# Quantised convolution and mixture of experts on eight cores: normalisation, gates and down projections moved between engines

## The chip, the cores and the metric

The kernel runs on the eight NeuronCores of one Trainium2 chip. Each core works on four of the 32 images, with no traffic between cores. The metric is the device time of the slowest core in microseconds (us), as the median of several executions. The engines of a core are called PE (TensorE, matmuls), DVE or VectorE, ACT or ScalarE, POOL or GpSimd, and SP or SyncE, which here only issues DMAs.

## The reference, cut

```
# layer 0: quantised 3x3 convolution, 64 -> 64 channels, 56x56, 32 images
ws  = max(mean(|w|), eps);       w = clip(round(w / ws), -1, 1) * ws
xs  = 127 / max(|x| over images and pixels, per channel)
x   = clip(round(x * xs), -128, 127) / xs
x   = conv(x, w) + bias
# layer 1: group norm (32 groups of 2 channels), then experts per pixel
xn    = (x - mu) * rsqrt(var + eps) * scale + bias;   t = xn as tokens x 64
probs = softmax(t @ Wg)                               # 8 experts
topw, topi = top_k(probs, 2);  topw /= sum(topw);  gates[t, topi] = topw
g = t @ w1[e] + b1;  u = t @ w3[e] + b3;  h = silu(g) * u
routed = sum_e gates[:, e] * (h @ w2[e] + b2[e])
shared = silu(t @ sw1 + sb1) * (t @ sw3 + sb3) @ sw2 + sb2
out    = x + routed + shared
```

## The kernel before, in words

The first 90 us read all 32 images to find the maximum of each channel. Then a core convolves its image 0 and half-way through it its image 1, and runs the experts image by image; the code calls the current image p (0 to 3) and the one being prepared n = p + 1. An image lies on 128 partitions as two halves of 64 channels (even and odd rows) with 1568 positions, cut into four tiles of 392.

An image's experts are 36 steps k: four steps for the shared expert (one per tile), then eight routed experts for tile 0, for tile 1 and so on. In a step PE makes g (`up_g`) and u (`up_u`), four fp32r matmuls each, as the weights are split into a high and a low part and both halves of the image have their tokens (`tok`, tiles toka and tokb, each with the high part on 64 partitions and the low part on the other 64). ACT makes s = silu(g) (`silu`), DVE h = (u + b) * s (`hidden`), PE the down projection of h into a bank `ye` (`down`, fp32), ACT evicts that with its bias (`expert_out`), and DVE or POOL multiplies it by the gate (`mix` on DVE, `gate` on POOL); POOL adds the product to the accumulator of the tile (`add`). g and u share three PSUM slots: u of step k waits for the silu of step k - 1, g of step k for h of step k - 2. There are two `ye` banks, and small matmuls (`aux`: group mean and variance, routing, logits, gate rows) borrow one of them, so a down projection that follows waits until ACT has copied the result out. There are twelve evicted outputs, `ye_sb`, and three products on DVE.

Beside the experts of image p, image n is prepared. All engines run in order, and the order is written by hand as the step at which each piece is issued (the tables AT_... for p > 0, FIRST_... for p = 0): statistics on DVE (`stats`, `aggregate`), group mean on PE, deviation on DVE, variance on PE, its power on POOL (`std`), gain and shift on DVE (`affine`), the normalised image xn on DVE (`apply`, two pieces), the tokens' high part on ACT (`t_high`, four activations), their low part on DVE (`t_low`, xn minus the high part, four instructions), routing and logits on PE, twelve small DVE instructions for the two best experts (`top2`), a tanh on ACT, seven for the gates (`gates`), and, at step 0 of the next image, the transpose of the gates on PE (`gate_rows`, gates split into a high and a low fp32r part). SP writes the gate rows to DRAM and loads them back broadcast to all partitions, one tile of 392 positions at a time, into two buffers that are used in turn. Image p + 2 is quantised on DVE (`quant`), rounded on ACT (`x_round`), and convolved at the end of image p (p = 0 and 1).

Down projections come in pairs at odd steps, those of steps k - 3 and k - 2, except in image 0's steps 2 to 13, where each step does that of step k - 2 (`downs`, BATCH_FROM = 14). In images 1 to 3 POOL multiplies the experts 2, 4, 6, 8 of each tile, in image 0 only 4 and 8 (`on_pool`). Products are made four steps after their step (LAG), in image 0 from step 17 on and then four in three steps (`mix_at`).

Of the kernel before, what the change touches and what calls it, by code (L numbers as in the profile page):

```python
# [83 lines left out]
NH = len(AT_APPLY)  # L84
# [30 lines left out]
def aux_before(p, k):  # L115

    return sum(at < (p, k) for at in AUX_AT.values())
# [17 lines left out]
def batched(p, k):  # L135

    return p > 0 or k >= BATCH_FROM
# [20 lines left out]
def on_pool(p, k):  # L158
    return k in POOL_STEPS and not in_tail(p, k) and (p > 0 or expert_of(k) % 4 == 0)
# [28 lines left out]
GN_LINKS = 2  # L188
TOP_LINKS = 17
# [3 lines left out]
def xn_parts(n, tiles):  # L193

    return tiles if n == 0 else TILES + NH * (n - 1) + -(-tiles * NH // TILES)

# [6 lines left out]
def conv_moe(nc, x, wT, w13, w2, wg, cb, gns, gnb, b13, b2, group, ident, fold, rev, out):  # L203
    ctx = ExitStack()
    with ctx:
# [25 lines left out]
        ident_r = sb("ident_r", [RB, RB], F32R)  # L231
# [34 lines left out]
        dev = sb("dev", [P, 1])  # L266
# [24 lines left out]
        gt_hi = sb("gt_hi", [RB, 2 * BLK, E], F32R)  # L291
        gt_lo = sb("gt_lo", [RB, 2 * BLK, E], F32R)
# [24 lines left out]
        def aux(n, what):  # L317

            p, k = AUX_AT[n, what]
            return ye[1 if p < 0 else (k + 1) % 2]  # L320
# [39 lines left out]
        gn_link = sem("gn_link")  # L360
# [30 lines left out]
        def product(p, k):  # L391

            return pprod if on_pool(p, k) else prod[routed(p, k).index((p, k)) % PROD_RING]

# [15 lines left out]
        def _(sp):  # L410
# [53 lines left out]

            load_oth(1)
# [4 lines left out]
            def body(p, par, prep, ahead):  # L470
                if ahead and p:

                    sp.wait_ge(x_used, XH * (p + 2))
                    load_x(p + 2)
                if p == 0:
                    store_gates(0, 0)
                    sp.wait_ge(gates_out, 16)
                    load_gates(0, 0, 0)
                    load_gates(0, 0, 1)
                store(p, 0)  # L480
                load_gates(p, par, 2)
                if ahead:
                    load_oth(p + 2)
                store(p, 1)
                load_gates(p, par, 3)
                store(p, 2)
                if prep:
                    store_gates(p + 1, 1 - par)

                    sp.wait_ge(gates_out, 16 * (p + 2))  # L490
                    load_gates(p + 1, 1 - par, 0)
                store(p, 3)
                if prep:
                    load_gates(p + 1, 1 - par, 1)
# [8 lines left out]
        def _(pool):  # L503
# [41 lines left out]

            pool.wait_ge(consts, N_CONST)
            std(0)
            std(1)

# [21 lines left out]

            def body(p, prep):
                for k in range(STEPS + LAG):
                    if k >= LAG and on_pool(p, k - LAG):
                        gate(p, k - LAG)
                    if k >= LAG + TILES and not in_tail(p, k - LAG):
                        add(p, k - LAG)
                    if p and prep and k == AT_RSTD:
                        std(p + 1)
# [5 lines left out]
        def _(act):  # L585
# [20 lines left out]
            def group_mean(n):  # L606
                act.wait_ge(aux_done, aux_use(n, "mean") + 1)
                act.activation(ngmean[:], aux(n, "mean")[:, 0:1], ACT.Copy, scale=-1.0).then_inc(aux_read, 1)

# [21 lines left out]
            def t_high(n, par, j, a):  # L631
# [6 lines left out]
                               scale=gain[half, 0:1], bias=shift_sb[half, 0:1]).then_inc(th_done, 1)  # L638

# [32 lines left out]
            act.activation(ident_r[:], ident_sb[:], ACT.Copy).then_inc(moe_w, 1)  # L672
# [56 lines left out]
            def body(p, par, prep, ahead):  # L729
                n, npar = p + 1, 1 - par  # L730
                at_high = AT_HIGH if p else FIRST_HIGH
# [5 lines left out]
                for k in range(STEPS):  # L737
# [4 lines left out]
                    if not batched(p, k):  # L742
                        for q, m in downs(p, k):
                            expert_out(q, m)
# [21 lines left out]
                    if ahead and k in AT_ROUND:  # L766
                        x_round(p + 2, AT_ROUND.index(k))
                    if batched(p, k):
                        for q, m in downs(p, k):
                            expert_out(q, m)  # L770
# [8 lines left out]
        def _(dve):  # L779
# [130 lines left out]
            def gn(n, j, ins):  # L910

                ins.then_inc(gn_link, 1)
                dve.wait_ge(gn_link, GN_LINKS * n + j + 1)

            def deviation(n):


                dve.wait_ge(mean_done, n + 1)
                dve.wait_ge(aux_read, aux_use(n, "mean") + 1)
                gn(n, 0, dve.tensor_tensor(dev[:], mv[:, 0:1], ngmean[:], ALU.add))  # L920
                dve.scalar_tensor_tensor(dev2[:], dev[:], dev[:, 0:1], mv[:, 1:2], ALU.mult, ALU.add
                                         ).then_inc(dev_done, 1)

            def affine(n):

                if n:

                    dve.wait_ge(th_done, tok_parts(n - 1, TILES, 1))
                dve.wait_ge(rstd_done, n + 1)
                gn(n, 1, dve.tensor_tensor(gain[:], rstd[:], gns_sb[:], ALU.mult))  # L930
# [3 lines left out]
            def apply(n, par, j):  # L934

                tiles = TILES // NH if n else 1
                part = slice(j * tiles * TN, (j + 1) * tiles * TN)
                if j == 0:

                    dve.wait_ge(affine_done, n + 1)  # L940
                    if n:

                        dve.wait_ge(tl_done, tok_parts(n - 1, TILES, 1))
                    else:

                        dve.wait_ge(q_done, XH * 2)
                dve.tensor_scalar(xn[:, part], x1[par][:, part], gain[:, 0:1], shift_sb[:, 0:1], ALU.mult, ALU.add
                                  ).then_inc(xn_done, 1)
# [11 lines left out]
            def over_e(a):  # L960
                return a[:].unsqueeze(2).broadcast_to([RB, 2 * BLK, E])

            rev_b = rev_sb[:].unsqueeze(1).broadcast_to([RB, 2 * BLK, E])

            def after(n, j):

                if n or j:
                    dve.wait_ge(top_link, TOP_LINKS * n + j)

# [473 lines left out]
```

## Time and profile before

| | us |
|---|---|
| median of 3 runs (494.27 to 495.02) | 494.91 |
| the profiled execution | 491.2 |
| its span, slowest core | 489.7 |
| spans of the eight cores | 486.3 to 489.7 |
| PE busy | 391.2 (80%) |
| DVE busy | 343.0 (70%) |
| ACT busy | 260.3 (53%) |
| POOL busy | 218.3 (45%) |

Busy shares are means over a first stretch in which DMA and DVE work and PE waits, and a second in which PE is nearly always busy. A matmul's record overlaps the next one's, so the pitch from one start to the next says more than a record's length. A group's mean mixes instructions that ran alone with such that waited for something inside.

### The profile page before, as it was taken

The page shows a single profiled execution, that of the slowest core. Times are in us where ns is not written, and L with a number is a line of the kernel's source. Part 1 is how long each engine was busy: PE and PEld are TensorE (multiplying, and loading weights), DVE is VectorE, ACT ScalarE, POOL GpSimd, SP SyncE. Part 2 cuts the span into 40 slices and gives each one's busy share as a digit, 9 for nine tenths or more (in the row PEclk, how much of TensorE's full clock was granted, in tenths as well). Part 3 has the DMA queues.
Part 4 walks back from the last instruction along what each step waited for, and adds up shares of the span by engine and source line. Part 5 has one row for each costly group of instructions (what it writes and reads, how often), then busy time and mean ns, then how long its engine had stood idle before and what let it go on. Part 6 is the DMA issues. An engine that isn't in the chain of part 4 may idle for free.

```text
span 489.7 us, 8256 instructions; the slowest of 8 cores (486.3 to 489.7 us)
## 1 busy us (share of the span) xinstructions
PE 391.2 (80%) x2102; PEld 290.1 (59%) x2102; DVE 343.0 (70%) x445; ACT 260.3 (53%) x364; POOL 218.3 (45%) x227
## 2 busy tenths in 40 slices
PE   0000004998997999999989999999899999999994
PEld 0000004996665766687657767867667767767762
DVE  1587677756778899828696994377969865565465
ACT  0010000557675766546767665468566666666663
POOL 6010600050000467826466667135656673466764
PEclk9999999999999999999999999999999999999999
DMA  7999999340006508506706360083061408406510
GB/s 213 300 326 323 333 336 316 120 125 2 0 1 155 118 22 210 133 25 150 197 1 150 82 133 19 9 216 64 2 150 49 101 25 194 88 17 133 131 35 17
DMA packets 12844, 61.46 MB, mean 126 GB/s; under 512 B 2816, under 2 KB 5504, under 8 KB 10624
## 3 DMA queue, kind: packets, MB, share of 16 engines
q1 hardware_dynamic: 10992, 59.01, 44.2%
q10 hardware_dynamic: 1808, 1.93, 1.4%
q8 instruction: 19, 0.31, 0.3%
q14 instruction: 25, 0.20, 0.2%
HBM read 54.91 MB, written 3.61 MB: 120 GB/s over the span
## 4 chain that ended last, share of the span: by engine, by line
PE 65%; DMA 14%; DVE 9%; issue 5%; ACT 5%; SPq 0%; DVEq 0%; POOL 0%; POOLq 0%; ACTq 0%
PE slot L1302 39%; PE ye L1341 18%; DMA amring<-in_x 14%; PE slot L1167 6%; DVE amall L794 3%; ACT s L713 2%; DVE h L1061 2%; PE ye L1236 1%; ACT tokb L637 1%; DVE mstage L1061 1%; DVE tokb L957 1%; ACT toka L637 1%; DVE prod L1085 1%; PE ye L1246 1%; DVE toka L957 0%
## 5 line engine op out<-in xcount | busy, mean ns | idle before, releaser
L1302 PE MATMUL slot<-toka,mw 128*128 128x392 f32 x576 | 206.0, 358 | 7.0 <-DVE h L1061 4.3
L1302 PE MATMUL slot<-tokb,mw 128*128 128x392 f32 x576 | 196.5, 341 | 0.0
L1061 DVE SCALAR_TENSOR_TENSOR h<-slot,b_sb,s 128x784 f32<-128x784 f32 x108 | 111.3, 1031 | 92.5 <-ACT s L713 91.8
L713 ACT ACTIVATE s<-slot,b_sb 128x784 f32<-128x784 f32 x144 | 131.8, 915 | 54.7 <-PE slot L1302 52.9
L1302 PEld LDWEIGHTS slot<-toka,mw 128*128 128x128 f32 x576 | 108.1, 188 | 56.2 <-issue 51.9
L569 POOL TENSOR_TENSOR acc<-acc,prod 128x392 f32<-128x392 f32 x70 | 74.8, 1069 | 139.6 <-DVE prod L1085 138.0
L1302 PEld LDWEIGHTS slot<-tokb,mw 128*128 128x128 f32 x576 | 108.5, 188 | 0.0
L1341 PE MATMUL ye<-h,w_sb 128*64 128x392 f32 x432 | 87.6, 510 | 0.2 <-ACT yes L725 0.2
L725 ACT ACTIVATE yes<-ye,b_sb 128x392 f32<-128x392 f32 x108 | 63.4, 588 | 41.2 <-PE ye L1341 37.8
L569 POOL TENSOR_TENSOR acc<-acc,pprod 128x392 f32<-128x392 f32 x54 | 57.8, 1071 | 11.0 <-POOL pprod L558 11.0
L794 DVE TENSOR_REDUCE amall<-amring 128x1 f32<-128x1568 f32 x28 | 49.9, 1785 | 18.3 <-DMA amring<-in_x 18.0
L1341 PEld LDWEIGHTS ye<-h,w_sb 128*64 128x64 f32 x432 | 24.3, 135 | 32.1 <-issue 32.1
L1061 DVE SCALAR_TENSOR_TENSOR mstage<-slot,b_sb,s 128x784 f32<-128x784 f32 x36 | 37.1, 1029 | 7.3 <-ACT s L713 7.2
L1270 PE MATMUL ye<-half_sb 128*128 128x128 f32 x68 | 10.5, 327 | 36.3 <-DVE amall L794 35.9
L558 POOL TENSOR_TENSOR pprod<-yes,amring 128x392 f32<-128x392 f32 x35 | 37.4, 1068 | 0.0
L1265 PE MATMUL ye<-wsum,half_sb 128*128 128x1 f32 x2 | 0.6, 347 | 44.0 <-DVE wsum L805 44.0
L1085 DVE TENSOR_TENSOR prod<-yes,amring 128x392 f32<-128x392 f32 x57 | 33.3, 591 | 0.1
L1270 PEld LDWEIGHTS ye<-half_sb 128*128 128x128 f32 x68 | 10.1, 240 | 36.5 <-issue 36.5
L1341 PE MATMUL ye<-mstage,w_sb 128*64 128x392 f32 x144 | 30.0, 494 | 0.0
L653 ACT ACTIVATE q_own<-qtmp,magic_sb 128x784 fp32r<-128x784 f32 x6 | 5.6, 944 | 45.6 <-DVE qtmp L856 45.6
L1265 PEld LDWEIGHTS ye<-wsum,half_sb 128*128 128x128 f32 x2 | 0.5, 310 | 43.9 <-issue 43.9
L725 ACT ACTIVATE mstage<-ye,b_sb 128x392 f32<-128x392 f32 x36 | 20.8, 586 | 7.1 <-PE ye L1341 5.9
(111 smaller groups left out, 346.3 us busy)
## 6 DMA issues: line engine op xcount, KB each, us to landing
amring<-gates_d SPq DMA_DIRECT2D x32, 784.0 KB, 10.5
amring<-in_x SPq DMA_DIRECT2D x29, 784.0 KB, 7.9
out<-acc SPq DMA_DIRECT2D x16, 196.0 KB, 2.0
xin<-in_x SPq DMA_DIRECT2D x3, 784.0 KB, 8.3
q_oth<-q_own SPq DMA_DIRECT2D x6, 391.5 KB, 5.3
amring<-in_x SPq DMA_DIRECT2D x3, 392.0 KB, 7.0
mstage<-in_w ACTq DMA_DIRECT2D x1, 1152.0 KB, 6.2
amring<-in_x SPq DMA_DIRECT2D x2, 196.0 KB, 6.6
```

Source lines behind the costliest of these rows:

```text
L558: pool.tensor_tensor(pprod[:], ye_sb[k % YE_RING][:], gb[t % 2][:, e - 1, :], ALU.mult).then_inc(mixed_p, 1)
L569: pool.tensor_tensor(acc[t][:], acc[t][:], product(p, k)[:], ALU.add).then_inc(acc_done, 1)
L637: act.activation(tok[par][a][half, part], x1[par][half, part], ACT.Identity, scale=gain[half, 0:1], bias=shift_sb[half, 0:1]).then_inc(th_ ...
L713: act.activation(s_sb[k % 2][:], g_slot(k)[:, :, 0:TN], ACT.Silu, bias=b13_sb[:, expert_of(k), 0:1]).then_inc(s_done, 1)
L725: act.activation(ye_sb[k % YE_RING][:], ye[k % 2][:, 0:TN], ACT.Identity, bias=b2_sb[:, expert_of(k):expert_of(k) + 1]).then_inc(ye_read, 1)
L794: dve.tensor_reduce(amall[:, 0, i * AM_RING + j + 1:i * AM_RING + j + 2], amring[:, j, :], AX.X, ALU.max, apply_absolute_value=True).then_ ...
L1061: dve.scalar_tensor_tensor(h_sb[k % H_RING][:], u_slot(k)[:, :, 0:TN], b13_sb[:, expert_of(k), 1:2], s_sb[k % 2][:], ALU.add, ALU.mult).th ...
L1085: dve.tensor_tensor(product(p, k)[:], ye_sb[k % YE_RING][:], gb[t % 2][:, e - 1, :], ALU.mult).then_inc(mixed_v, 1)
L1167: ins = pe.matmul(conv_out[t], cw[:, k, hl, dx].rearrange("p a c -> p (a c)"), (q_own, q_oth)[k][n % 2][:, t * TR:(t + 1) * TR, dx:dx + W] ...
L1270: pe.matmul(ye[0][:, 0:P], half_sb[:], half_sb[:], start=True, stop=True)
L1302: ins = pe.matmul(out[:, a, 0:TN], mw[:, expert_of(k), w, part, :], tok[par][a][:, tokens(k)], start=start, stop=not start)
L1341: ins = pe.matmul(ye[k % 2][a * C:(a + 1) * C, 0:TN], w2_sb[:, expert_of(k), :], h_sb[k % H_RING][:, a, :], start=True, stop=True)
```

## The change

The normalised image of images 1 to 3 is written by ACT (`xn_all`) instead of DVE; image 0 keeps DVE (`first_apply`). The deviation (mean, square, sum) is made by ACT. The affine of images 1 to 3 is made by POOL in three instructions behind `std`; image 0 keeps DVE. The gates are no longer split: the last two DVE instructions go, and `gate_rows` does four fp32 matmuls instead of eight fp32r ones. Of the remaining five gate operations the last three are POOL's for images 1 to 3. POOL multiplies experts 2, 4, 6, 8 in image 0 too. Down projections are in pairs from image 0's first steps on; within a step they come after the small matmuls, which now all use bank 1. The tables change: statistics start before step 0, the token parts and the normalised image are spread over steps 6 to 15, routing is at step 17, `top2` and the gates spread to step 30, quantising image p + 2 comes earlier. In SP's queue gate loads wait for the last product that reads a buffer and not for the stored tile, and the load of image 3 moves into image 0.

```
-BATCH_FROM = 14
-AT_STATS, AT_AGGR, AT_MEAN, AT_DEV, AT_VAR, AT_RSTD, AT_AFFINE, AT_APPLY = (0, 1, 1, 2), 3, 4, 5, 6, 6, 8, (9, 11)
-AT_HIGH, AT_LOW = (10, 10, 12, 12), (11, 13, 13, 15)
-AT_QUANT, AT_ROUND, AT_ROUTE, AT_LOGITS = (17, 17), (18, 20), 16, 18
-AT_TOP, AT_TANH = (19, 19, 19, 21, 21, 21, 23, 23, 23, 25, 25, 25), 24
-AT_GATES = 27, 27, 27, 29, 29, 29, 31
+AT_STATS, AT_AGGR, AT_MEAN, AT_VAR, AT_RSTD = (-1, -1, -1, 0), 1, 2, 4, 5
+AT_HIGH, AT_XN, AT_LOW = (6, 6, 10, 10), (8, 12), (9, 11, 13, 15)
+AT_QUANT, AT_ROUND, AT_ROUTE, AT_LOGITS = (5, 7), (14, 16), 17, 18
+AT_TOP, AT_TANH = (19, 19, 21, 21, 23, 23, 25, 25, 25, 27, 27, 29), 26
+AT_GATES = 29, 29, 30, 30, 30
+GATES_ON_POOL = 2, 3, 4
...
-FIRST_TOP, FIRST_TANH, FIRST_GATES, FIRST_GT = (5, 5, 5, 6, 6, 6, 7, 7, 8, 8, 8, 9), 8, (9, 9, 10, 10, 10, 11, 11), 12
-FIRST_STATS, FIRST_AGGR, FIRST_MEAN, FIRST_DEV, FIRST_VAR, FIRST_AFFINE, FIRST_APPLY = (3, 3, 4, 4), 5, 6, 7, 8, 10, (11, 12)
-FIRST_HIGH, FIRST_LOW = (11, 11, 12, 12), (12, 13, 14, 15)
+FIRST_TOP, FIRST_TANH, FIRST_GATES, FIRST_GT = (5, 5, 5, 5, 6, 7, 7, 7, 7, 7, 8, 8), 8, (9, 9, 9, 9, 9), 11
+FIRST_STATS, FIRST_AGGR, FIRST_MEAN, FIRST_VAR = (3, 3, 3, 3), 3, 5, 6
+FIRST_HIGH, FIRST_XN, FIRST_LOW = (8, 8, 12, 12), (10, 14), (11, 11, 15, 15)
+FIRST_QUANT, FIRST_ROUND = (13, 17), (14, 18)
...
 def downs(p, k):
-    if not batched(p, k):
-        return [(p, k - 2)] if k >= 2 else []
     if k % 2 == 0:
         return []
-    return [(p, m) if m >= 0 else (p - 1, m + STEPS) for m in (k - 3, k - 2)]
+    return [(p, m) if m >= 0 else (p - 1, m + STEPS) for m in (k - 3, k - 2) if p or m >= 0]
...
 def on_pool(p, k):
-    return k in POOL_STEPS and not in_tail(p, k) and (p > 0 or expert_of(k) % 4 == 0)
+    return k in POOL_STEPS and not in_tail(p, k)
...
         def gate_values(engine, n, j):
             if j == 2:
                 after(engine, n, 13)
                 engine.tensor_tensor(gt[:], oh1[:], over_e(p1), ALU.mult).then_inc(top_link, 1)
...
             def body(p, par, prep, ahead):                      # sync
-                store(p, 0)
-                load_gates(p, par, 2)
+                gates_free(p, 0)
+                load_gates(p, par, 2)
+                store(p, 0)
...
+            def affine(n):                                      # gpsimd
+                pool.wait_ge(rstd_done, n + 1)
...
+                pool.tensor_tensor(gain[:], rstd[:], gns_sb[:], ALU.mult).then_inc(gain_done, 1)
+                pool.wait_ge(gain_done, 2 * n - 1)
+                pool.tensor_tensor(shift_sb[:], ngmean[:], gain[:], ALU.mult).then_inc(gain_done, 1)
+                pool.wait_ge(gain_done, 2 * n)
+                pool.tensor_tensor(shift_sb[:], shift_sb[:], gnb_sb[:], ALU.add).then_inc(affine_done, 1)
...
             def group_mean(n):                                  # scalar
...
+                act.activation(dev_sq[:], mv[:, 0:1], ACT.Square, bias=ngmean[:, 0:1]).then_inc(sq_done, 1)
+                act.wait_ge(sq_done, n + 1)
+                act.activation(dev2[:], dev_sq[:], ACT.Identity, bias=mv[:, 1:2]).then_inc(dev_done, 1)
...
+            def xn_all(n, par, j):                              # scalar
...
+                act.activation(xn[:, part], x1[par][:, part], ACT.Identity,
+                               scale=gain[:, 0:1], bias=shift_sb[:, 0:1]).then_inc(xn_done, 1)
...
             def gate_rows(n):                                   # tensor
                 for b in range(TB):
-                    for m, part in enumerate((gt_hi, gt_lo)):
...
+                    ins = pe.matmul(aux(n, "gates")[0:GRP * E, b * RB:(b + 1) * RB],
+                                    gt[:, b * GRP:(b + 1) * GRP, :].rearrange("p g e -> p (g e)"), ident_sb[:],
+                                    start=True, stop=True)
...
             def body(p, par, prep, ahead):                      # tensor
...
                     up_u(p, k, par, prep)
-                    for q, m in downs(p, k):
-                        down(q, m, (p, k))
...
                     if prep and k == AT_LOGITS:
                         logits(n)
+                    for q, m in downs(p, k):
+                        down(q, m, (p, k))
```

## Rows read from the trace of the kernel before

**Rows 1.** The page's head: span of the slowest core.

```profile
span 489.7 us, 8256 instructions; the slowest of 8 cores (486.3 to 489.7 us)
```

**Rows 2.** Stretches of the span: length, then busy time (instructions) of each engine.

```profile
115.10:143.67 28.57, 28.57 (x149) 19.65 (x149) 21.05 (x41) 18.08 (x28) 0.55 (x1) 1.00 0.01 1
143.67:161.94 18.27, 15.19 (x82) 10.04 (x81) 13.15 (x17) 11.89 (x17) 0.00 (x0) 1.00 0.61 137
161.94:205.87 43.93, 42.00 (x227) 29.59 (x225) 41.65 (x58) 29.13 (x41) 31.75 (x29) 1.00 0.51 121
...
214.82:256.30 41.48, 39.37 (x213) 28.02 (x213) 33.23 (x44) 29.71 (x41) 22.11 (x20) 1.00 0.42 105
...
311.40:352.60 41.20, 39.14 (x213) 28.06 (x212) 31.37 (x42) 29.61 (x41) 19.25 (x18) 1.00 0.35 86
```

The engines in rows 2 are PE, PEld (weight loads), DVE, ACT, POOL; then PE's granted clock as a share of 2.4 GHz, the DMA share and GB/s.

**Rows 3.** Timeline, PE: start, length, work; in brackets the idle time before.

```profile
157.44 0.42 PE L1236 MATMUL ye<-toka,wg_r 128*128 128x392 f32 x1 [1.79 <-DVE tokb L957]
...
256.30 0.42 PE L1236 MATMUL ye<-toka,wg_r 128*128 128x392 f32 x1 [0.89 <-DVE tokb L957]
```

**Rows 4.** Timeline, PE: down projections, image 0's steps 7, 8, image 1's 9, 11, 13.

```profile
131.25 0.88 PE L1341 MATMUL ye<-h,w_sb 128*64 128x392 f32 x4
...
133.69 0.88 PE L1341 MATMUL ye<-h,w_sb 128*64 128x392 f32 x4
...
237.11 0.88 PE L1341 MATMUL ye<-h,w_sb 128*64 128x392 f32 x4
...
241.66 1.54 PE L1341 MATMUL ye<-h,w_sb 128*64 128x392 f32 x8
...
246.51 0.88 PE L1341 MATMUL ye<-h,w_sb 128*64 128x392 f32 x4
```

**Rows 5.** Timeline, PE: logits and gate rows, each with the next up projection.

```profile
123.82 0.91 PE L1246 MATMUL ye<-fold_sb,lgT 128*98 128x64 f32 x8
124.54 0.43 PE L1302 MATMUL slot<-toka,mw 128*128 128x392 f32 x1
...
216.24 0.21 PE L1257 MATMUL ye<-ident_r,gt_hi 98*64 98x98 f32 x1
...
216.69 0.41 PE L1302 MATMUL slot<-toka,mw 128*128 128x392 f32 x1
```

**Rows 6.** Timeline, DVE: a comparison and a normalised piece, GpSimd still and adding.

```profile
128.33 0.42 DVE L979 TENSOR_TENSOR eq<-lg,m 98x256 f32<-98x256 f32 x1
...
143.72 0.68 DVE L947 TENSOR_SCALAR xn<-x,gain,shift_sb 128x784 f32<-128x784 f32 x1
...
168.48 1.13 DVE L979 TENSOR_TENSOR eq<-lg,m 98x256 f32<-98x256 f32 x1
...
244.69 1.51 DVE L947 TENSOR_SCALAR xn<-x,gain,shift_sb 128x784 f32<-128x784 f32 x1
```

**Rows 7.** Groups of ACT by line and shape: busy us, mean ns, idle before.

```profile
L637 ACT ACTIVATE toka<-x,shift_sb,gain 64x784 fp32r<-64x784 f32 x6 | 6.2, 1034 | 0.0
...
L653 ACT ACTIVATE q_own<-qtmp,magic_sb 128x784 fp32r<-128x784 f32 x6 | 5.6, 944 | 45.6 <-DVE qtmp L856 45.6
...
L666 ACT ACT_TABLE_LOAD x1 | 1.3, 1283 | 34.6 <-DMA rev_sb<-in_rev 34.6
```

**Rows 8.** Timeline, POOL and ACT around image 1's step 6.

```profile
229.53 1.03 POOL L569 TENSOR_TENSOR acc<-acc,pprod 128x392 f32<-128x392 f32 x1 [0.20 <-POOL pprod L558]
231.57 0.55 POOL L544 TENSOR_TENSOR rstd<-gvar,mhalf_sb 128x1 f32<-128x1 f32 x1 [1.02 <-ACT gvar L613]
...
230.17 0.92 ACT L713 ACTIVATE s<-slot,b_sb 128x784 f32<-128x784 f32 x1 [0.32 <-PE slot L1302]
```

**Rows 9.** Groups of POOL by line and shape: busy us, mean ns, idle before.

```profile
L569 POOL TENSOR_TENSOR acc<-acc,prod 128x392 f32<-128x392 f32 x70 | 74.8, 1069 | 139.6 <-DVE prod L1085 138.0
...
L521 POOL TENSOR_TENSOR wg_r<-gstage,wg_r 128x8 fp32r<-128x8 f32 x8 | 1.3, 202 | 0.1
```

**Rows 10.** The page's DMA issues: count, KB each, us from issue to landing.

```profile
amring<-gates_d SPq DMA_DIRECT2D x32, 784.0 KB, 10.5
```

More of the change, by code:

```diff
@@ L115, in aux_before @@
 def aux_before(p, k):
-    return sum(at < (p, k) for at in AUX_AT.values())
+    return sum(at <= (p, k) for at in AUX_AT.values())
 def aux_use(n, what):
@@ L548, in _ @@
             std(1)
+            affine(1)
             def gate(p, k):
@@ L570, in add, with small @@
                                    ).then_inc(acc_done, 1)
-            def body(p, prep):
[L573 to L579, printed above, removed]
+            def small(n, first, last):
+                if n > 1 and first <= AT_RSTD < last:
+                    std(n)
+                    affine(n)
+                for j in GATES_ON_POOL:
+                    if first <= AT_GATES[j] < last:
+                        gate_values(pool, n, j)
+            def body(p, prep):
+                at = 0
+                for k in range(TILES, STEPS):
+                    if prep:
+                        small(p + 1, at, mix_at(p, k))
+                    at = mix_at(p, k)
+                    if on_pool(p, k):
+                        gate(p, k)
+                    if not in_tail(p, k):
+                        add(p, k)
             for p in range(N_IMG):
@@ L765, in body @@
                             t_high(n, npar, i // 2, i % 2)
[L766 to L770, printed above, removed]
+                    for j in range(NH):
+                        if prep and at_xn[j] == k:
+                            xn_all(n, npar, j)
+                    if ahead and k in (AT_ROUND if p else FIRST_ROUND):
+                        x_round(p + 2, (AT_ROUND if p else FIRST_ROUND).index(k))
+                    for q, m in downs(p, k):
+                        expert_out(q, m)
                 if not prep:
@@ L908, in aggregate, with first_affine, first_apply @@
                 dve.bn_aggr(mv[:], st6[:].rearrange("p t s -> p (t s)")).then_inc(mean_done, 1)
[L910 to L930, printed above, removed]
+            def first_affine():
+                dve.wait_ge(rstd_done, 1)
+                link_first(dve.tensor_tensor(gain[:], rstd[:], gns_sb[:], ALU.mult))
                 dve.scalar_tensor_tensor(shift_sb[:], ngmean[:], gain[:, 0:1], gnb_sb[:], ALU.mult, ALU.add
                                          ).then_inc(affine_done, 1)
[L934 to L947, printed above, removed]
+            def first_apply(t):
+                part = slice(t * TN, (t + 1) * TN)
+                if t == 0:
+                    dve.wait_ge(affine_done, 1)
+                    dve.wait_ge(q_done, XH * 2)
+                dve.tensor_scalar(xn[:, part], x1[0][:, part], gain[:, 0:1], shift_sb[:, 0:1], ALU.mult, ALU.add
                                   ).then_inc(xn_done, 1)
@@ L1041, in _ @@
             aggregate(0)
-            deviation(0)
-            affine(0)
-            apply(0, 0, 0)
+            first_affine()
+            first_apply(0)
             for a in range(2):
@@ L1109, in body @@
                 n, npar = p + 1, 1 - par
-                at_apply, at_low = (AT_APPLY, AT_LOW) if p else (FIRST_APPLY, FIRST_LOW)
-                at_stats = AT_STATS if p else FIRST_STATS
+                at_low, at_stats = (AT_LOW, AT_STATS) if p else (FIRST_LOW, FIRST_STATS)
+                for t in range(TILES):
+                    if prep and at_stats[t] < 0:
+                        stats(n, npar, t)
                 for k in range(STEPS):
@@ L1124, in body @@
                         small(n, k, False)
-                    if prep and k == (AT_DEV if p else FIRST_DEV):
-                        deviation(n)
                     if p == 0:
@@ L1138, in body @@
                         small(n, k, True)
-                    if prep and k == (AT_AFFINE if p else FIRST_AFFINE):
-                        affine(n)
-                    for j in range(NH):
-                        if prep and at_apply[j] == k:
-                            apply(n, npar, j)
                     for i in range(2 * NH):
@@ L1147, in body @@
                     for j in range(XH):
-                        if ahead and AT_QUANT[j] == k:
+                        if ahead and (AT_QUANT if p else FIRST_QUANT)[j] == k:
                             quant(p + 2, j)
@@ L1365, in body @@
                         logits(n)
+                    for q, m in downs(p, k):
+                        down(q, m, (p, k))
                 if ahead:
```

134 lines of the change are left out of this document (69 added, 65 removed).

## The prediction

> **What bounds the kernel now.** I read the span first, then the busy time of each engine in stretches that follow the images, then PE's own timeline for the pitch of its steps and its gaps, then the queue that each gap names. The profiled span is 489.7 us [rows 1]. The stretch before rows 2 begin, 115 us, is the maximum over all images and the first convolutions; the diff leaves that nearly alone, and I count the few instructions that move there at nothing. From then on PE is the bound. In image 0's steps 2 to 12 it is busy for all of its 28.57 us [rows 2], so time taken off PE's own work there comes off the end. Elsewhere it has gaps: 3.08 us around image 0's steps 13 to 17 (18.27 less 15.19), 1.93 us in its steps 18 to 35, 2.11 us in the first half of image 1 and 2.06 us in that of image 2 [rows 2]. The second halves of images 1 and 2 and nearly all of image 3 have none. So 9.2 us of PE idle lies within the change's reach.
>
> The gaps end with VectorE: the routing matmuls of image 2 wait 0.89 us for the last low part of the tokens, and those of image 1 wait 1.79 us [rows 3]. In image 0's steps 18 to 35 VectorE is busy for 41.65 of 43.93 us [rows 2], so there it paces PE through the product h, on which the up projection two steps later waits.
>
> **Down projections in pairs.** A step of image 0 with one down projection takes 133.69 - 131.25 = 2.44 us, two of them 4.88. A pair of steps with its two downs together takes 241.66 - 237.11 = 4.55 us [rows 4]. Before, 12 downs of image 0 stand alone; after, they make six pairs: 6 x 0.33 = **-1.9 us**. PE has no idle there to hide it. Part could be lost where ScalarE, with two evictions in a row, comes late; I keep -1.0 to -2.0.
>
> **Gate rows in one fp32 pass instead of high and low parts.** The eight small matmuls now take 216.69 - 216.24 = 0.45 us. Four fp32 matmuls of another kind, the logits with 64 columns each, take 124.54 - 123.82 = 0.72 us [rows 5]. The new four have 98 columns. The nearest row as it stands gives 0.72, scaled by columns 1.10; I take 0.80, as much of such a short matmul doesn't grow with its columns. That is 0.35 us more, four times: **+1.4 us** (1.1 to 2.6), on PE and uncovered. VectorE loses two instructions per image by it.
>
> **Normalised image on ScalarE.** VectorE loses two instructions of 128x784 per image; one took 0.68 us while GpSimd stood still and 1.51 us beside a working one [rows 6]. ScalarE gains two. Its nearest rows are 0.94 us (128x784 from SBUF) and 1.03 us (64x784, with scale and bias as tiles) [rows 7]; I take 1.03. Each of images 1 to 3 then asks two such activations, four token activations and, where an image follows the next, two roundings, nearly all in even steps. One extra in an even step fits: it delays only the eviction of the odd step, which has slack until the downs are over. Two in one step do not quite: where the kernel before has two token activations in step 10, the pair behind it takes 246.51 - 241.66 = 4.85 us, 0.30 more than without [rows 4]. That price I put at every double: steps 6 and 10 in images 1 and 2, steps 8, 12 and 14 in image 0. An eviction held past the next silu would cost more; bounds 0 and 0.6 each.
>
> **Low parts and routing later.** The four low parts go to steps 9, 11, 13, 15, one to each pair of steps, and routing from step 16 to 17, so in images 1 and 2 both waits of rows 3 and the waits for h before them should go. What takes their place in PE's order: routing now stands in front of the two downs, and the second of these waits until ScalarE has copied the routing result out of the shared bank. The first down (half of a pair) covers nearly all of that copy; I put 0.2 us at each. So images 1 and 2 lose their 2.1 us and the 0.3 of the old double, and get 2 x 0.3 + 0.2 back: -1.6 each, **-3.2 us** together. Mean and variance keep an even step, and I give them nothing.
>
> In image 0 both low parts of its second half stand in step 15, behind a normalised image and a rounding that share ScalarE's step 14. By the durations in rows 6 and 7 the last ends about 1 us after PE is ready to route (bounds 0 and 1.8, the wait of before). With three doubles (0.9), three waits for a copy (routing at steps 3 and 17, gate rows at 11; 0.6), and 0.4 left in steps 18 to 35, image 0 keeps 2.9 of its 5.0 us: **-2.1 us**. The 0.4 rests on VectorE: it loses there 8 products, and the last gate operations, together some 9 us of its 41.65, and gets back waits for GpSimd's port.
>
> **More on GpSimd.** In image 0 it takes 8 more products of 1.07 us [rows 9], and per following image three gate operations and three tiny ones for the affine; gate operations have six steps until PE wants them. What it does delays VectorE: the same 98x256 comparison took 0.42 us while GpSimd stood still and 1.13 us while it added [rows 6]. The Trainium skill says why in "GPSIMD Engine Reference", section "Key points": the two share their SBUF interfaces, and VectorE's instructions with two SBUF inputs, or in a two-port mode, contend. That rule speaks against this change, and the trace agrees by those two rows; by it the products that leave VectorE come back in part as waits, which is the third rival.
>
> The affine has a second price. GpSimd runs in order, and in image 1 it ends image 0's last addition at 229.53 + 1.03 = 230.6 us; its power for image 2, from which the affine is made, takes 0.55 us [rows 8]. That addition hangs on products that VectorE issues in steps 2 and 3, which don't move. Behind the power come three tiny operations (0.20 each, by a 128x8 one [rows 9], and 0.2 between an instruction and the one that needs it [rows 8]). So the affine is ready near 232.5, while ScalarE, whose silu of step 6 ends at 230.17 + 0.92 = 231.1 [rows 8], now wants it at once: it waits 1.4 us with the next silu queued behind it, and PE after that. Some is slack: **+1.0 us** (0 to 2.0). In image 2 GpSimd is done some two steps earlier, as its products keep the pace of the steps from the start; during image 0 it has nothing else to do before step 17.
>
> **SyncE.** Gate loads now wait for products instead of additions, so they go out a little earlier; a load takes 10.5 us to land [rows 10], and the first product of each third and fourth tile is some seven steps behind the last reader of its buffer. The stores and the next image's load move behind them, and nothing on the path waits for those. I count 0; its price if GpSimd lags by more than about 2 us stands in the third rival.
>
> **Sum.** -1.9 + 1.4 - 3.2 - 2.1 + 1.0 = -4.8 us; the variance and the first image's statistics, which lose a trip to VectorE, may give half a us more: -5.3. Against the profiled execution, 491.2 us with the 1.5 us around its span, that is 485.9. The median of the runs is 3.7 us above that execution; I carry the difference over: 494.9 - 5.3 = **489.6 us**.
>
> **Rivals.** All prices are those of the sum above.
>
> **ScalarE and GpSimd hold nothing up** (chance 0.15). The affine comes in time, doubles and copies cost PE nothing. Then 1.0, 2.1 (seven doubles) and 1.0 (five copies) of the prices above vanish: near 485.5. For it: ScalarE has been busy only 29.71 of 41.48 us in image 1's first half [rows 2]. Against: the 4.85 us pitch.
>
> **ScalarE takes over the bound** (0.20). Doubles cost 0.6 and image 1's wait 2.0: 2.1 + 1.0 us back, and 1.0 of the pairs' gain goes: near 493.7. The rows speak on both sides as for the first rival.
>
> **GpSimd and VectorE choke each other in image 0** (0.09, slower). Its 32 additions and 16 products are 48 x 1.07 = 51 us for some 24 steps of 2.28 us = 55 us. If VectorE slips one instruction of 0.42 us [rows 6] in behind every second of GpSimd's, it needs 51 + 24 x 0.42 = 61 us and falls behind; from a lag of about 2 us on, the gates of the third tile land too late, VectorE stands, and each of its some 25 two-input instructions waits 0.5 us longer. That is 12 us against the 9 saved: image 0 keeps its 5.0 us, gets 3 more, and the affine of image 2 is 2 us later still. -5.3 + 2.1 + 3 + 2 = +1.8: near 496.7. Against: the backlog can drain during the next convolution, when VectorE rests.
>
> **The square needs another activation table** (0.04, slower). The one load in the trace takes 1.28 us [rows 7]; two per image make 8 x 1.28 = 10.3 us between silus, of which a third may fall into ScalarE's idle time; 6 to 7 us would come back: near 496. The Trainium skill ("ScalarE: Activation LUTs", section "Table sets: the hidden batching unit") lists copy and identity among those that every set carries; the trace agrees for these two, with a single load, and shows nothing on the square.
>
> **It cancels** (0.08): half of the gross gains (1.9 + 4.8 + 5.0 + 0.5 = 12.2, so -6.1) against all prices (1.4 + 1.6 + 2.9 + 1.0 = 6.9): +0.8, near 495.7.
>
> **How the numbers follow.** The forecast itself (487 to 491.5) gets 0.44. Range 485.0 to 494.0: it takes in the first two rivals and the bounds of the prices, and leaves out the slower ones and the ends. A difference below 0.2%, 1 us, can't be told from none here. Faster 0.79, same 0.08, slower 0.13.
>
> **What would show it.** Pairs: a pitch of 4.55 us from image 0's third step on. Gate rows: 0.8 us between their first matmul and the next up projection. Low parts: no wait at images 2's and 3's routing, one of about 1 us at image 1's. Affine: ScalarE waiting for GpSimd at image 1's step 6 and in no other image. Contention: GpSimd's mean per addition staying near 1.07 us. I would be wrong above all if VectorE stays over 95% busy in image 0, or if a table load stands beside the square.

## The result and the profile after

The changed kernel takes 497.26 us (median of 8 runs, 496.00 to 501.53) against 494.49 us for the kernel before (8 runs, 493.61 to 495.02): a ratio of 1.0067, 95% interval 1.0047 to 1.0086. A second comparison gave 1.0059 (1.0041 to 1.0077). Runs e1 to e4 below were timed while cores 0 to 3 had a granted clock near 0.97 in every kernel, the one before included, so their ratios are of medians (499.06 us for the kernel before) and have no interval, and the table takes core 5 for e1 to e3. The forecast of 489.6 us, in a range of 485.0 to 494.0, missed: the change costs 2.8 us where 5.3 us were to be gained.

The page of the profiled execution (497.39 us): span, busy time, the chain that ended last by lines, and two DMA issues.

```profile
span 495.9 us, 8193 instructions; the slowest of 8 cores (488.7 to 495.9 us)
PE 393.1 (79%) x2102; PEld 292.4 (59%) x2102; DVE 318.7 (64%) x400; ACT 267.4 (54%) x377; POOL 238.3 (48%) x253
...
PE slot L1317 39%; PE ye L1357 18%; DMA amring<-in_x 14%; PE slot L1182 7%; DMA out<-acc 5%; DVE amall L858 3%; PE ye L1252 1%; POOL pprod L595 1%; ACT s L778 1%; DVE h L1079 1%; PE ye L1272 1%; PE ye L1262 1%; POOL acc L606 0%; DVE amall L889 0%; ACT tokb L690 0%
...
amring<-gates_d SPq DMA_DIRECT2D x32, 784.0 KB, 9.3
...
out<-acc SPq DMA_DIRECT2D x16, 196.0 KB, 9.1
```

VectorE did lose work: it is busy for 318.7 us, 343.0 before. But a store of the output now stands in the chain with 5%, and a store takes 9.1 us to land; in the profile of before it took 2.0 us.

**Who waits for a store.** The issues of SyncE at the border of images 0 and 1, then VectorE's and PE's rows that follow, and the same place in images 2 and 3 (timelines of core 5):

```profile
217.76 11.67 SPq L472 DMA_DIRECT2D amring<-gates_d  x4
229.53 0.52 SPq L479 DMA_DIRECT2D out<-acc  x1
...
234.90 1.03 DVE L1079 SCALAR_TENSOR_TENSOR mstage<-slot,b_sb,s 128x784 f32<-128x784 f32 x1 [3.70 <-ACT s L778]
239.94 0.57 DVE L1092 TENSOR_TENSOR acc<-yes,x 128x392 f32<-128x392 f32 x1 [4.01 <-DMA out<-acc]
240.43 0.62 DVE L920 TENSOR_SCALAR qtmp<-xin,xs 128x784 f32<-128x784 f32 x1
240.96 1.03 DVE L1079 SCALAR_TENSOR_TENSOR h<-slot,b_sb,s 128x784 f32<-128x784 f32 x1
...
242.14 0.42 PE L1317 MATMUL slot<-toka,mw 128*128 128x392 f32 x1 [1.38 <-DVE h L1079]
...
340.58 0.42 PE L1317 MATMUL slot<-toka,mw 128*128 128x392 f32 x1 [3.31 <-DVE h L1079]
...
427.94 0.42 PE L1317 MATMUL slot<-toka,mw 128*128 128x392 f32 x1 [1.78 <-DVE h L1079]
```

The store of image 0's fourth tile goes out at 229.53 us, right behind the second pair of gate loads (196 KB behind two times 784 KB). It holds the accumulator `acc` of that tile until it has landed. In step 7 of image 1 VectorE writes the shared expert into that same `acc` (L1092): it is ready at 235.93 us and starts at 239.94 us. Behind it in VectorE's order stands the product h of the next step, and PE waits for that. The three waits for h make 6.5 us on this core; in the second comparison's profile (f0) they are 7.0 us on the worst core, 2.3 us on the best, and 4.8 us on the slowest core, where the clock also falls behind two of them.

The Trainium skill ("DMA: Bandwidth & Descriptors", section "Two DMAs through the same engine are not ordered") says that descriptors of one queue start in order on each DMA engine; these landings agree, 9.1 us behind the loads against 2.0 us ahead of them.

**The affine.** GpSimd, ScalarE and PE around image 1's step 6, then windows of PE (columns as in [rows 2]):

```profile
228.14 1.23 POOL L606 TENSOR_TENSOR acc<-acc,pprod 128x392 f32<-128x392 f32 x1 [0.20 <-POOL pprod L595]
229.32 0.87 POOL L569 TENSOR_TENSOR rstd<-gvar,mhalf_sb 128x1 f32<-128x1 f32 x1
230.46 0.19 POOL L576 TENSOR_TENSOR gain<-rstd,gns_sb 128x1 f32<-128x1 f32 x1 [0.27 <-POOL rstd L569]
...
231.40 0.19 POOL L580 TENSOR_TENSOR shift_sb<-shift_sb,gnb_sb 128x1 f32<-128x1 f32 x1
...
228.56 0.92 ACT L778 ACTIVATE s<-slot,b_sb 128x784 f32<-128x784 f32 x1 [0.30 <-PE slot L1317]
231.68 1.05 ACT L690 ACTIVATE toka<-x,shift_sb,gain 64x784 fp32r<-64x784 f32 x1 [2.19 <-POOL shift_sb L580]
...
234.88 0.41 PE L1317 MATMUL slot<-toka,mw 128*128 128x392 f32 x1 [1.90 <-ACT s L778]
...
234.00:236.00 2.00, 0.95 (x4) 0.65 (x4) 1.03 (x1) 2.00 (x4) 0.00 (x0) 1.00 1.03 263
236.00:238.00 2.00, 1.92 (x7) 1.95 (x8) 0.00 (x0) 1.80 (x3) 0.00 (x0) 0.59 1.00 201
238.00:240.00 2.00, 2.00 (x9) 0.85 (x9) 0.06 (x1) 0.54 (x1) 0.00 (x0) 0.55 0.38 100
```

ScalarE waits 2.19 us for the affine and PE 1.90 us for ScalarE. After that wait PE's granted clock falls from 1.00 to 0.50 (1.2 GHz) for 3.4 us; an up matmul then starts every 0.33 us instead of every 0.18 us.

**What went as planned**: gate rows, routing of images 1 and 2, two pairs of downs in image 0, the one table load.

```profile
214.03 0.89 PE L1272 MATMUL ye<-ident_sb,gt 98*64 98x98 f32 x8
214.85 0.44 PE L1317 MATMUL slot<-toka,mw 128*128 128x392 f32 x1
...
158.65 0.42 PE L1252 MATMUL ye<-toka,wg_r 128*128 128x392 f32 x1 [0.59 <-DVE tokb L999]
...
259.05 0.34 PE L1252 MATMUL ye<-toka,wg_r 128*128 128x392 f32 x1
...
133.44 1.54 PE L1357 MATMUL ye<-h,w_sb 128*64 128x392 f32 x8
137.99 0.88 PE L1357 MATMUL ye<-h,w_sb 128*64 128x392 f32 x4
...
L732 ACT ACT_TABLE_LOAD x1 | 1.3, 1283 | 36.8 <-DMA rev_sb<-in_rev 36.8
```

They answer to [rows 3 to 5, 7]: the gate rows take 214.85 - 214.03 = 0.82 us, the wait of 1.79 us is 0.59 us, that of 0.89 us is gone, the pitch of a pair is 4.55 us, and the square loads no second table.

### The profile page after: what moved, and what is told of

Its sections match the earlier page's. It is cut to its first block, busy times and chain, and to the rows that moved or that the text cites. A ratio compares the mean times of both kernels' runs of the same rounds, so it can differ in the third digit from the quotient of the medians.

```text
span 495.9 us, 8193 instructions; the slowest of 8 cores (488.7 to 495.9 us)
## 1 busy us (share of the span) xinstructions
PE 393.1 (79%) x2102; PEld 292.4 (59%) x2102; DVE 318.7 (64%) x400; ACT 267.4 (54%) x377; POOL 238.3 (48%) x253
## 3 DMA queue, kind: packets, MB, share of 16 engines
q10 hardware_dynamic: 1808, 1.93, 1.5%
## 4 chain that ended last, share of the span: by engine, by line
PE 66%; DMA 19%; DVE 6%; issue 4%; ACT 2%; POOL 1%; SPq 1%; POOLq 0%; DVEq 0%; ACTq 0%
PE slot L1317 39%; PE ye L1357 18%; DMA amring<-in_x 14%; PE slot L1182 7%; DMA out<-acc 5%; DVE amall L858 3%; PE ye L1252 1%; POOL pprod L595 1%; ACT s L778 1%; DVE h L1079 1%; PE ye L1272 1%; PE ye L1262 1%; POOL acc L606 0%; DVE amall L889 0%; ACT tokb L690 0%
## 5 line engine op out<-in xcount | busy, mean ns | idle before, releaser
L606 POOL TENSOR_TENSOR acc<-acc,prod 128x392 f32<-128x392 f32 x62 | 65.5, 1056 | 129.7 <-DVE prod L1103 128.2
L606 POOL TENSOR_TENSOR acc<-acc,pprod 128x392 f32<-128x392 f32 x62 | 67.0, 1081 | 13.2 <-POOL pprod L595 13.2
L595 POOL TENSOR_TENSOR pprod<-yes,amring 128x392 f32<-128x392 f32 x40 | 45.3, 1133 | 0.0
L1103 DVE TENSOR_TENSOR prod<-yes,amring 128x392 f32<-128x392 f32 x52 | 32.3, 620 | 0.9 <-DMA amring<-gates_d 0.8
L595 POOL TENSOR_TENSOR pprod<-mstage,amring 128x392 f32<-128x392 f32 x22 | 27.4, 1244 | 0.0
```

What stands on the lines that cost most here:

```text
L595: pool.tensor_tensor(pprod[:], ye_sb[k % YE_RING][:], gb[t % 2][:, e - 1, :], ALU.mult).then_inc(mixed_p, 1)
L606: pool.tensor_tensor(acc[t][:], acc[t][:], product(p, k)[:], ALU.add).then_inc(acc_done, 1)
L1103: dve.tensor_tensor(product(p, k)[:], ye_sb[k % YE_RING][:], gb[t % 2][:, e - 1, :], ALU.mult).then_inc(mixed_v, 1)
```

## The experiments

The theory: the change's own work is worth what was forecast or more, and two new waits eat it, first the store behind the gate loads, second the affine on GpSimd. Rivals: GpSimd and VectorE choke each other in image 0; ScalarE is the bound; the pairs don't pay.

This table is the common yardstick, made from VectorE's timeline: image 0 from the first up projection to the first product h of image 1, images 1 and 2 from first to next first, image 3 to its last product h. It leaves out the first stage, which varies by execution (below). The core is in brackets.

| kernel (core) | image 0 | 1 | 2 | 3 | sum, us | time to before |
|---|---|---|---|---|---|---|
| before (4) | 106.4 | 96.5 | 87.5 | 79.2 | 369.6 | 1 |
| changed (5) | 101.7 | 100.4 | 89.5 | 81.9 | 373.5 | 1.0067 |
| e1 stores first (5) | 101.6 | 98.4 | 86.2 | 79.9 | 366.1 | 0.991 |
| e2 affine ahead (5) | 101.6 | 103.9 | 90.5 | 81.7 | 377.7 | 1.010 |
| e3 before, stores late (5) | 107.8 | 101.1 | 91.0 | 81.1 | 381.0 | 1.021 |
| f1 fourth store first (5) | 101.6 | 98.9 | 86.2 | 80.1 | 366.8 | 0.9913 |
| g1 both mends (4) | 101.6 | 95.0 | 86.2 | 79.9 | 362.7 | 0.9841 |
| f2 both, single downs (2) | 104.3 | 95.0 | 86.2 | 79.9 | 365.4 | 0.9895 |
| f3 both, fewer products (5) | 103.3 | 95.1 | 86.1 | 80.0 | 364.5 | 0.9890 |
| g2 both, gates on VectorE (4) | 105.0 | 95.1 | 86.2 | 79.9 | 366.2 | 0.9929 |
| g3 both, two passes (4) | 104.4 | 94.7 | 85.8 | 79.3 | 364.2 | 0.9858 |
| g4 both, xn on VectorE (5) | 101.4 | 95.1 | 86.2 | 79.7 | 362.4 | 0.9837 |

**Stores ahead of the gate loads again** (e1):

```
-                gates_free(p, 0)
-                load_gates(p, par, 2)
                 store(p, 0)
+                load_gates(p, par, 2)
...
+                store(p, 3)
                 if prep:
-                    gates_free(p, 3)
                     load_gates(p + 1, 1 - par, 1)
-                store(p, 3)
```

> The kernel after, with SyncE's three stores put back ahead of the gate loads. Theory A (a store issued behind a gate load lands 9 us later instead of 2, and VectorE's first sum of the next image, which overwrites that accumulator, waits for it): the stores land in about 2 us again, VectorE's 8.9 us of waiting for out<-acc goes, PE's waits for h fall from 6.7 us on the slowest core to 1 or less, and the time falls by 3 to 5 us, to 492.5 to 494.5. Rival (GpSimd and VectorE hinder each other in image 0): no change, 497. Rival (a late affine alone): no change in the time, 497, as the 1.9 us wait for silu stays.

Measured 494.51 us, 0.991 of before. The store lands in 2.0 us, and PE has one wait left from image 1 on:

```profile
out<-acc SPq DMA_DIRECT2D x16, 196.0 KB, 2.0
```

```profile
231.93 0.50 PE L1315 MATMUL slot<-toka,mw 128*128 128x392 f32 x1 [1.90 <-ACT s L776]
```

With the queue's old order alone the change is faster than the kernel before.

**The affine ahead of image 0's last product on GpSimd** (e2): 

```
-                if n > 1 and first <= AT_RSTD < last:
+                if n > 2 and first <= AT_RSTD < last:
...
+                    if p == 0 and k == STEPS - 1:
+                        std(2)
+                        affine(2)
                     if on_pool(p, k):
                         gate(p, k)
```

> The kernel after, with GpSimd's power and affine for image 2 moved ahead of image 0's last product and addition. Theory B (in image 1 GpSimd is still busy with image 0 when ScalarE wants the affine; ScalarE waits 2.2 us with the next silu behind it, PE 1.9 us, and PE's clock then stands at half for about 3.5 us): the wait of ScalarE for shift_sb and the half clock go, and the time falls by 2 to 4 us, to 493.5 to 495.5. Theory A alone: what is won here is lost again at the store that follows within the same two steps, 496.5 to 497.3. Contention in image 0: no change, 497.

Measured 504.09 us, 1.010 of before: no gain. GpSimd's wait is gone, and the store's wait takes all of it (SyncE, VectorE and PE of core 5):

```profile
214.26 13.43 SPq L472 DMA_DIRECT2D amring<-gates_d  x4
227.84 0.46 SPq L479 DMA_DIRECT2D out<-acc  x1
...
238.08 0.57 DVE L1095 TENSOR_TENSOR acc<-yes,x 128x392 f32<-128x392 f32 x1 [7.97 <-DMA out<-acc]
...
240.27 0.66 PE L1320 MATMUL slot<-toka,mw 128*128 128x392 f32 x1 [6.89 <-DVE h L1082]
240.74 0.53 PE L1320 MATMUL slot<-tokb,mw 128*128 128x392 f32 x1
```

PE comes to step 7 earlier and waits 6.89 us instead of 1.38 us, since the landing sets the time; and behind that wait a matmul takes 0.53 us, the half clock again, instead of 0.34 us. The edit also delays the store itself: the affine now stands ahead of the last addition on GpSimd, and the store goes out 118.3 us after the first up projection instead of 116.6 us. So image 1 is even 3.5 us longer than in the changed kernel, and e2 is not the affine's price alone.

**The kernel before with the changed SyncE queue alone** (e3; its diff is the SyncE part of the change):

> The kernel before, with the body of SyncE's queue of the kernel after and nothing else of the change. Theory A: stores land in 8 to 10 us instead of 2, VectorE waits for out<-acc in images 1 to 3, and the time rises by 3 to 6 us, to 497.5 to 500.5. If the queue's order is harmless and the loss lies in the work moved to GpSimd or ScalarE: 494 to 495, or a little less, as gate loads go out earlier.

Measured 509.37 us, 1.021: 10.3 us lost, more than expected. The same waits stand at step 7 of images 1 to 3 (core 5):

```profile
241.84 0.48 PE L1311 MATMUL slot<-toka,mw 128*128 128x392 f32 x1 [3.10 <-DVE h L1070]
...
341.87 0.42 PE L1311 MATMUL slot<-toka,mw 128*128 128x392 f32 x1 [2.28 <-DVE h L1070]
...
432.02 0.42 PE L1311 MATMUL slot<-toka,mw 128*128 128x392 f32 x1 [1.80 <-DVE h L1070]
```

Images 1 to 3 are 4.6, 3.5 and 1.9 us longer than before, so more than these waits; image 0's 1.4 us come from a clock fall (last section).

**Both mends** (e4, and g1 in a later comparison with a kernel before of 493.02 us):

> The kernel after with both edits: stores ahead of the gate loads, and the affine of image 2 ahead of image 0's last product. Theories A and B together: PE's waits from image 1 on nearly vanish, and what the prediction counted as gain is left: 488 to 491.5. If contention in image 0 or the first stage is a cause of its own, it stays above 493.

> The changed kernel with both mends (stores ahead of the gate loads, GpSimd's power and affine of image 2 ahead of image 0's last product), as the yardstick for the next three and against the kernel before on another chip. Theory: the two mended waits were all that the change lost; the rest is worth 6.8 us by the product h of the last step, counted from the first up projection (362.6 against 369.6 us): 0.985 to 0.988 of the kernel before. Rival: the gain on the first chip came from its own clock; then 0.990 or more.

Measured 491.57 us, 0.985, and 485.21 us, 0.9841 (0.9828 to 0.9854). This is the version that beats both kernels, by 7.8 us the one before. From image 1 on PE has no wait above 0.15 us until the last downs (core 4 of both).

**The changed kernel again, and with one store moved** (f0 and f1; f1 is the last piece of e1's diff alone):

> The changed kernel as it is, beside the next three runs. Two things are open. First, in its profile the first convolution began at 94.5 us, in the kernel before at 90.8 us on the same core. If that belongs to the one execution (theory), it begins here at 90 to 92 us, as in the other runs; if the change made the first stage longer (rival), it begins at 93.5 us or later. Second, the stores: theory expects again a store landing of about 9 us and waits of PE for h at the seventh step of images 1, 2 and 3, in sum 6 us or more on the slowest core; time 1.005 to 1.010 of the kernel before.

> The changed kernel with one line moved: the store of an image's fourth tile goes out ahead of the next image's gate load again, the other three stores stay behind theirs. The theory is that only this store is waited for (by the sum of the next image's step 7), so this line alone gives what all three stores together gave: 0.990 to 0.993 of the kernel before, the landing of the other stores still near 9 us, and no wait of PE for h at step 7. Rival: the other stores and the image load that moved behind the gate loads cost as well; then it stays at 0.996 or above.

f0: 1.0059; its first convolution begins at 90.9 us on core 5, so the late start in the first profile belonged to that execution. f1: 0.9913 (0.9899 to 0.9927), as much as e1, with the median store still landing in 7.0 us. The fourth store goes out ahead of the loads, and VectorE's sum no longer waits for it (core 5):

```profile
226.61 0.34 SPq L479 DMA_DIRECT2D out<-acc  x1
227.00 1.08 SPq L472 DMA_DIRECT2D amring<-gates_d  x2
...
233.02 0.56 DVE L1092 TENSOR_TENSOR acc<-yes,x 128x392 f32<-128x392 f32 x1
```

One line is worth 1.0059 - 0.9913, or 7.2 us.

The runs that follow have both mends beside their own edit, and are compared with g1.

**Single downs in image 0's first 14 steps** (f2):

```
 def downs(p, k):
+    if p == 0 and k < 14:
+        return [(p, k - 2)] if k >= 2 else []
```

> The changed kernel with stores first and the affine ahead of image 0's last product, and image 0's first 14 steps back to one down projection per step: the price of the pairs alone. The forecast put them at -1.9 us (1.0 to 2.0), so this run should be 1.0 to 1.9 us slower than the one with both mends (0.985 of the kernel before): 0.987 to 0.989. If ScalarE's two evictions in a row eat the gain (rival), it stays at 0.985.

0.9895 (0.9879 to 0.9912): 2.7 us slower than g1 by the ratios, and in the table, all of it in image 0. In this order the pairs pay more than forecast.

**Image 0's GpSimd products cut to one in four experts** (f3):

```
-    return k in POOL_STEPS and not in_tail(p, k)
+    return k in POOL_STEPS and not in_tail(p, k) and (p > 0 or expert_of(k) % 4 == 0)
```

> The changed kernel with both mends, and image 0's products on GpSimd cut from two in four experts to one in four, as in the kernel before; VectorE takes the other 8. The choke rival says that GpSimd's extra 8 products of 1.07 us slow VectorE in image 0: then this run is faster than the one with both mends by 1 us or more (0.983 or less of the kernel before). The forecast put the relief of VectorE at 5 us of work, with 0.4 us of it on the path: then this run is slower by 0.4 to 1.5 us (0.986 to 0.988). If neither engine paces PE there, no change (0.985).

0.9890 (0.9875 to 0.9906), 1.8 us slower than g1 in the table and 2.4 us by the ratios. The choke rival falls: GpSimd's extra products help.

**Last gate operations back on VectorE** (g2, `GATES_ON_POOL = ()`):

> Both mends, and the last three gate operations of images 1 to 3 back on VectorE: what it is worth that GpSimd does them. PE has no wait in these steps in either kernel's profile, so theory says no change: within 0.5 us of the run with both mends. Rival: beside GpSimd's additions each takes VectorE 1.1 instead of 0.4 us and h comes late: slower by 1 to 3 us.

0.9929 (0.9911 to 0.9948), 3.5 us slower in the table and 4.3 us by the ratios, against the expectation of no change. All of it is in image 0's last steps; images 1 to 3 don't change. VectorE waits 1.64 us for a gate load there, the three operations behind that take 0.49, 1.25 and 1.23 us, and PE waits for h (core 4):

```profile
193.14 0.41 PE L1318 MATMUL slot<-toka,mw 128*128 128x392 f32 x1 [0.67 <-DVE h L1080]
...
197.30 0.41 PE L1318 MATMUL slot<-toka,mw 128*128 128x392 f32 x1 [2.48 <-DVE mstage L1080]
```

**Gate rows in two passes again** (g3):

```
-AT_GATES = 29, 29, 30, 30, 30
+AT_GATES = 29, 29, 30, 30, 30, 33, 33
...
+                    for m, part in enumerate((gt_hi, gt_lo)):
+                        ins = pe.matmul(aux(n, "gates")[0:GRP * E, b * RB:(b + 1) * RB],
```

> Both mends, and the gate rows in two passes of high and low parts again, as in the kernel before, the two extra VectorE operations in step 33. The gate rows take 0.89 us in fp32 against 0.45 us in two passes, and the first pair of steps of images 1 to 3 is 5.53 instead of 5.03 us. Theory: 1.3 to 2.0 us faster than the run with both mends. Rival: the high part waits on VectorE for GpSimd's last gate operation and h comes late; then no gain or a loss.

0.9858 (0.9841 to 0.9874): no gain, where 1.3 to 2.0 us were expected. Images 1 to 3 are 0.3 to 0.6 us shorter each, but image 0 gives back 2.8 us: its own gate rows now wait 1.59 us (core 4), and on this core its last six steps take 1.7 us more, as VectorE waits 1.41 us for a gate load and the two added instructions push the last products h.

```profile
142.36 0.23 PE L1284 MATMUL ye<-ident_r,gt_hi 98*64 98x98 f32 x1 [1.59 <-DVE gt_lo L1065]
```

**Normalised image back on VectorE** (g4; `xn_all` in the same steps, as a `tensor_scalar`):

> Both mends, and the normalised image of images 1 to 3 back on VectorE in the same steps: the price of the change's first part. The forecast's view: two instructions of up to 1.5 us beside GpSimd push h back in steps 8 to 13, where the kernel before waited; slower than the run with both mends by 1 to 4 us. Rival: VectorE is busy for 64% only and takes them in its gaps; then within 0.5 us, or faster, since ScalarE loses its second extra.

0.9837 (0.9824 to 0.9850): the same as g1, where 1 to 4 us more were expected. The part that names the change is worth nothing beside the rest of it.

## Why the prediction was wrong

By differences of the measured ratios times 492.6 us (the kernel before beside f0 and f1), the loss divides so: g1 is worth -7.8 us; without the affine's mend +3.5 us (0.9913 less 0.9841; in the table e1, which differs from g1 in that alone, gives 3.4); with the fourth store behind the loads +7.2 us. Together that is f0's +2.9 us, as it must be, since each term is the difference of two runs; mended in the other order, as in e2, the shares are others. The forecast had -6.3, +1.0 and 0.

- **SyncE, the step that failed.** "The stores and the next image's load move behind them, and nothing on the path waits for those. I count 0". The fourth store is waited for, in the next image's step 7, and cost 7.2 us. The rows were at hand: a load takes 10.5 us to land [rows 10], and the wait for the store stands in the code of `mix`, ahead of the shared expert's sum. The prediction looked for a price only where GpSimd lags; the store goes out at the usual moment, right behind the last addition, and only its landing is late.
- **The affine, mis-sized.** Forecast: ready 1.4 us late, +1.0 us, at most 2.0. Measured 2.19 us of ScalarE's wait, 1.90 us of it on PE ("some is slack" was wrong, as the silu stood right behind), and then the half clock: 3.5 us. Of the 0.8 us by which ScalarE waited longer, about half is GpSimd's last addition, which ended 0.1 us ahead of the silu (229.37 to 229.48 us) and not 0.5 as in [rows 8]; the rest is the chain behind it, 2.2 us instead of 1.9.
- **Pairs**: the pitch of 4.55 us was right, and 6 x 0.33 is 2.0 and not 1.9. Undone in the new order they cost 2.7 us (f2), of which steps 4, 5, 10 and 11, where small matmuls stand ahead of a down, take 1.7. But image 0's steps 2 to 13 as a whole are only 0.4 us shorter in g1 than before (32.1 against 32.5 us), where the prediction's terms for them (pairs -1.9, gate rows +0.35, a double +0.3, two copies +0.4) make -0.85. No run splits what the small matmuls cost there.
- **Gate rows**: 0.82 us from their first matmul to the next up projection, where 0.80 was taken; but the first pair of steps of image 3, in which nothing else changed, takes 5.54 us in g1 against 5.03 us. So 0.5 us each, within its bounds.
- **Doubles**: in g1 the pairs of steps 8, 9 and 12, 13 of images 1 and 2, behind the two token activations of steps 6 and 10, take 4.84 to 4.87 us against 4.55 us, the 0.3 us that was forecast. They do so in g4 too, so the normalised image has no part in it; no run took a double away.
- **Low parts and routing later**: image 1 is 1.5 us shorter in g1 and image 2 1.3 us, both with 0.5 us of gate rows in them, so -2.0 and -1.8 where -1.6 each stood. g4 has the same, so this gain is the timetable's; no run moved the low parts alone. Image 1's routing waits 0.59 us where about 1.0 was expected.
- **Image 0**: -4.8 us where pairs, image 0's own term and its gate rows made -3.7 (1.9 + 2.1 less 0.35). Of the difference, 0.8 us lies in steps 18 to 35: the prediction left 0.4 of their 1.93 us of idle time, a gain of 1.5 us; none is left, and from the start of step 18 to that of step 35 they take 38.6 us instead of 40.9, 2.3 us less. VectorE is busy there for 80% of the time, 96% before (row below), so the sign that was named above all, over 95%, didn't come. Undone in the new order VectorE's relief costs 1.8 us (f3) and 3.5 us (g2). These, like f2's 2.7 us, are prices in the new order, and can't be added to a gain over the old. (f3's expectation took the 0.4 us, which was the idle time to be left, for the gain.)
- **Rivals.** The choke fell (f3, and GpSimd's additions keep means of 1.06 and 1.08 us), the square's table too. ScalarE as the bound: g4 takes two activations per image from it and gains nothing. None of the five was what happened; a wait for the landing of a store was not among them.

Steps 18 to 34 of image 0 in the changed kernel (core 5, columns as in [rows 2]):

```profile
161.96:200.56 38.60, 38.60 (x210) 28.06 (x209) 30.80 (x41) 26.38 (x37) 33.03 (x30) 1.00 0.49 109
```

Not settled: why the waits for the store differ by core, from 2.3 to 7.0 us in one execution. No run changed that alone.

## What to carry to other kernels

When a diff reorders a DMA queue, list for every transfer that moves back who waits for its end, not only for its data: a store's reader is whoever overwrites its source. Price it by the landing time of what now stands ahead of it, not by its own. And mend the latest wait first: the affine's mend gained nothing while the landing of a store set the time (and it sent that store out later), and 3.5 us once that wait was gone.

## What the runs showed of the hardware that was not expected

**A wait of 1.9 us can cost twice.** In f1 all eight cores have the same wait of PE for the affine, 1.90 to 1.93 us. On six of them the granted clock then falls to 0.50 (1.2 GHz), on cores 2 and 3 it stays at 1.00. Core 0, whose wait ends at 234.04 us, and core 2, whose wait ends at 231.35 us:

```profile
235.00:236.00 1.00, 0.86 (x3) 0.79 (x3) 1.00 (x3) 1.00 (x2) 0.00 (x0) 0.50 1.20 251
236.00:237.00 1.00, 1.00 (x4) 1.00 (x4) 1.00 (x3) 0.58 (x1) 0.00 (x0) 0.50 1.06 213
237.00:238.00 1.00, 1.00 (x4) 0.67 (x3) 0.53 (x2) 0.91 (x1) 0.33 (x1) 0.50 0.57 113
```

```profile
232.00:233.00 1.00, 0.75 (x5) 0.48 (x4) 1.00 (x3) 1.00 (x3) 0.00 (x0) 1.00 1.33 276
233.00:234.00 1.00, 1.00 (x7) 0.89 (x5) 1.00 (x2) 1.00 (x2) 0.00 (x0) 1.00 1.00 201
```

Image 1 takes 98.7 us on core 0 and 97.3 us on core 2: the fall is worth 1.4 us. Nor does the length of the wait decide it: ahead of image 1's routing the kernel before waits 1.79 to 1.81 us on all eight cores, and in that one execution cores 6 and 7 lose their clock to 0.50 and the other six keep it; e3 waits 1.80 us at the same place on core 5, loses it, and its image 0 is 1.4 us longer.

**The first stage varies by execution and core**: the first convolution began between 89.4 and 94.5 us in the profiles of f1, f3 and the changed kernel, and on core 5 of the changed kernel at 94.5 us in one execution and 90.9 us in another, while from the first up projection to the last product h the eight cores of g1, all without a fall of the clock until then, lie between 362.7 and 363.5 us, and cores 4 to 7 of e4 between 362.6 and 363.6 us. That is why the table starts there.
